# Decoder block: half of the heads' values weighted ahead of the output weights, and self-attention keys from one ternary array

## The edit

1. Heads 0 to 7 of cross-attention: `values_by_key` makes their values with the keys on partitions; `values_weighted` multiplies them by the transposed probabilities, which gives the weighted values transposed (128 channels x 128 tokens per head), even heads in one bank and odd heads in another; VectorE copies both to `oT`; `first_output` multiplies those by Wo. Heads 8 to 15 keep the old way (`second_output`). Both sum into one bank.
2. The keys of self-attention use one ternary array `wkT`, made like that of the values.
3. The four small products (two sequences, two halves) that give each token's scale as a column move behind the mask products.
4. The halves of Wv and of Wo are loaded in another order, and the ScalarE and VectorE read-outs follow the new lists.

```diff
-        RING = "c0 c1 c2 c3 v0 v1 v2 v3 o0 k0 k1 k2 o1 o3 o5 p1 o7".split()
+        RING = "c0 c1 c2 c3 v2 v3 n0 n1 o4 k0 k1 k2 o5 p0 p1".split()
-        LATE = "k3 o2 p0 o4 o6".split()
+        LATE = "k3 o6 u0 o7".split()
...
 # SyncE
-            for i in range(2):
+            for i in (1, 0):
                 sp.dma_start(Wv_sb[:, i * half:(i + 1) * half], Wv[:, i * half:(i + 1) * half]).then_inc(ld_wv[i], 16)
...
 # VectorE, self-attention
+            below(1)
             dve.wait_ge(cst_zero, 1)
-            signed(1, 1)
-            signed(1, 0)
+            ternary(1)
             below(2)
...
 # VectorE and ScalarE, end of cross-attention
-            late_read_out("o2")
-            late_read_out("p0")
-            late_read_out("o4")
+            late_read_out("o6")
+            late_read_out("u0")
+            dve.wait_ge(odd_mm, 1)
+            dve.tensor_copy(flat(oT[:, 1]), pair[0][:]).then_inc(odd_r, 1)
+            late_read_out("o7")
             cross_probs(1)
-            late_read_out("o6")
...
-            read("o1")
-            cross_numerators(1, 0, 3)
-            read("o3")
-            cross_numerators(1, 3, HP)
             read("o5")
+            read("p0")
+            cross_numerators(1)
             read("p1")
-            read("o7")
...
 # TensorE, new products
+            def values_by_key(b, parts=(0, 1)):
...
+                first_heads = Wv_sb[:, 0:HP * XD].rearrange("p (h q d) -> p h q d", q=2, d=XD)
+                for part in parts:
+                    n = HP // 4
+                    for q in range(2):
+                        last = pe.matmul(ring_bank(f"n{b}")[halves[q], part * n * XD:(part + 1) * n * XD],
+                                         ctxT_sb[:, halves[b]], first_heads[:, part * n:(part + 1) * n, q, :],
+                                         start=True, stop=True)
...
+            def values_weighted():
...
+                for hp in range(HP // 2):
+                    for b in range(PAIR):
+                        for q, dst in enumerate((late_bank("u0"), pair[0])):
+                            last = pe.matmul(dst[:, hp * P + b * SEQ:hp * P + (b + 1) * SEQ], v_key[halves[q], b, hp, :],
+                                             PTb[halves[q], hp, halves[b]], start=True, stop=True)
...
+            def first_output(q, first, end):
...
+                for hp in range(first, end):
+                    pe.matmul(small[:, 0:DIM], oT[:, q, hp, :], Wo_sb[:, 2 * hp + q, :], start=q + hp == 0, stop=False,
+                              skip_group_check=True)
...
 # TensorE, queries and keys of self-attention: the keys now
+            pe.wait_ge(wkT_r, 1)
+            for k in range(KT):
+                for blk in range(BLK):
+                    last = pe.matmul(at[1][:, blk * P:(blk + 1) * P], flat(wkT[:, k, blk * HPB:(blk + 1) * HPB, :]),
+                                     xqT[:, k, :], start=k + blk == 0, stop=k == KT - 1, skip_group_check=True)
...
 # TensorE, cross-attention
             keys(3)
-            values(0)
-            values(1)
-            values(2, (0,))
+            values(2)
+            values(3)
+            values_by_key(0, (0,))
...
-            values(3)
-            value_outputs(0, (0,))
+            values_by_key(1)
+            value_outputs(4, (0,))
...
-            value_outputs(1)
+            value_outputs(5)
             query_squares(1)
             cross_scores(1)
-            value_outputs(2)
             probs_by_key(0)
-            value_outputs(3)
-            value_outputs(4)
-            cross_output(0, 4)
-            value_outputs(5)
+            value_outputs(6)
+            values_weighted()
+            value_outputs(7)
+            first_output(0, 0, 4)
+            first_output(1, 0, 2)
             probs_by_key(1)
-            value_outputs(6)
-            value_outputs(7)
-            cross_output(4, 6)
-            cross_output(6, 7)
-            cross_output(7, HP)
+            first_output(1, 2, 4)
+            second_output(4, HP)
```

More of the change, by code:

```diff
@@ L106, in decoder_block @@
         below_at = sb("below_at", [P, 2])
-        minus = sb("minus", [P, 2, KT * DIM], BF16)
-        signs = sb("signs", [P, 2, 2, KT, HEADS, ROWS], BF16)
+        minus = sb("minus", [P, 3, KT * DIM], BF16)
+        signs = sb("signs", [P, 2, KT, HEADS, ROWS], BF16)
+        wkT = sb("wkT", [P, KT, HEADS, ROWS], BF16)
         wvT = sb("wvT", [P, KT, DIM], BF16)
@@ L146, in decoder_block @@
         kgT = sb("kgT", [P, HEADS, P])
-        vT = sb("vT", [P, HEADS, P])
-        VWo = sb("VWo", [P, HP, PAIR, DIM])
+        v_key = sb("v_key", [P, PAIR, HP // 2, XD])
+        vT = sb("vT", [P, HP, P])
+        VWo = sb("VWo", [P, HP // 2, PAIR, DIM])
+        oT = sb("oT", [P, 2, HP // 2, P])
         b_sum = sb("b_sum", [P, 2])
@@ L209, in decoder_block @@
             "cst_zero cst_part ident_r mask_r ident_b_r ones_r")
-        (wsum_r, wsum_half_r, wtot_mm, wtot_r, low_r, high_r, wmean_r, minus_r, signs_r, wvT_r, ptot_mm, wpT_r) = sems(
-            "wsum_r wsum_half_r wtot_mm wtot_r low_r high_r wmean_r minus_r signs_r wvT_r ptot_mm wpT_r")
+        (wsum_r, wsum_half_r, wtot_mm, wtot_r, low_r, high_r, wmean_r, minus_r, signs_r, wkT_r, wvT_r, ptot_mm, wpT_r) = sems(
+            "wsum_r wsum_half_r wtot_mm wtot_r low_r high_r wmean_r minus_r signs_r wkT_r wvT_r ptot_mm wpT_r")
         (a_st_r, a_mv_r, xc_r, a_amax_r, a_ln_r, a_sd_r, a_r0_r, a_step_r, a_nw_r, x_up_r, xq_r, a_deq_r, a_exp_r,
-         xq_tp, xqT_r, a_row_mm, a_row_r, a_both_r) = sems(
+         xq_tp, xqT_r, a_row_mm, a_both_mm, a_row_r, a_both_r) = sems(
             "a_st_r a_mv_r xc_r a_amax_r a_ln_r a_sd_r a_r0_r a_step_r a_nw_r x_up_r xq_r a_deq_r a_exp_r "
-            "xq_tp xqT_r a_row_mm a_row_r a_both_r")
+            "xq_tp xqT_r a_row_mm a_both_mm a_row_r a_both_r")
         (q_mm, k_mm, v_mm, qTa_r, kTa_r, vbd_r, s_part, s_mm, a_mx_r, Sa_r, Ea_r, pa_tp, PTa_r, pa2_tp, PTa2_r, o_mm, o_step, oq_r,
@@ L224, in decoder_block @@
         ring_full, ring_read, late_full, late_read = sems("ring_full ring_read late_full late_read")
+        odd_mm, odd_r = sems("odd_mm odd_r")
         (b_mean_r, b_st_r, b_mv_r, b_eps_r, xc2_r, xc2_tp, xc2T_r, qx_mm, qT_r, q_sq_r, q_ss_mm, q_ms_r, q_ln_r, q_r0_r,
@@ L302, in _ @@
             sp.dma_start(wp_raw[:], w_projT).then_inc(ld_wproj, 16)
-            for i in range(2):
+            for i in (1, 0):
                 sp.dma_start(Wv_sb[:, i * half:(i + 1) * half], Wv[:, i * half:(i + 1) * half]).then_inc(ld_wv[i], 16)
             sp.dma_start(g2_sb[:], g2).then_inc(ld_g, 16)
-            for j in range(2):
+            for j in range(2, CHUNKS):
                 sp.dma_start(Wo_sb[:, chunk(j), :], Wo[j]).then_inc(ld_wo[j], 16)
@@ L309, in _ @@
                 sp.dma_start(Wq_sb[:, j], Wq[j]).then_inc(ld_wq[j], 16)
-            for j in range(2, CHUNKS):
+            for j in range(2):
                 sp.dma_start(Wo_sb[:, chunk(j), :], Wo[j]).then_inc(ld_wo[j], 16)
@@ L325, in _ @@
             pool.memset(vbd[:], 0.0)
-            pool.memset(signs[:, 1, 1], 0.0)
+            pool.memset(wkT[:], 0.0)
             pool.memset(eps_col[:], LN_EPS).then_inc(cst_zero, 1)
@@ L405, in read @@
                 elif kind == "v":
-                    act.activation(flat(vT[:, chunk(i), :]), src, ACT.Copy).then_inc(ring_read, 1)
+                    act.activation(flat(vT[:, chunk(i - 2), :]), src, ACT.Copy).then_inc(ring_read, 1)
+                elif kind == "n":
+                    act.activation(flat(v_key[:, i]), src, ACT.Copy).then_inc(ring_read, 1)
                 elif kind == "k":
@@ L411, in read @@
                 elif kind == "o":
-                    act.activation(flat(VWo[:, i]), src, ACT.Copy).then_inc(ring_read, 1)
+                    act.activation(flat(VWo[:, i - 4]), src, ACT.Copy).then_inc(ring_read, 1)
                 else:
-                    act.activation(flat(PTb[:, HP // 2:HP, :]), src, ACT.Copy).then_inc(ring_read, 1)
+                    act.activation(flat(PTb[:, i * HP // 2:(i + 1) * HP // 2, :]), src, ACT.Copy).then_inc(ring_read, 1)
             def query_squares(j):
@@ L452, in _ @@
             act.activation(a_row[:], small[:, P:2 * P], ACT.Copy).then_inc(a_row_r, 1)
+            act.wait_ge(a_both_mm, 1)
             act.activation(a_both[:], small[:, 2 * P:2 * P + PAIR], ACT.Copy).then_inc(a_both_r, 1)
@@ L480, in _ @@
             read("c3")
-            read("v0")
-            read("v1")
+            read("v2")
+            read("v3")
             act.wait_ge(oq_tp, 1)
@@ L485, in _ @@
             keys_rms(0)
-            read("v2")
-            read("v3")
+            read("n0")
+            read("n1")
             act.wait_ge(xc2_tp, 1)
             act.activation(flat(xc2T[:]), small[:, 0:KT * P], ACT.Copy).then_inc(xc2T_r, 1)
-            read("o0")
+            read("o4")
             keys_rms(1)
@@ L534, in newton, with signed @@
```

(128 more changed lines are left out.)

## The program it belongs to

```python
# x (16, 64, 256), ctx (16, 64, 128); w_qkv (768, 256), w_proj (256, 256)
# Wq (256, 2048), Wk and Wv (128, 2048), Wo (2048, 256): 16 heads of 128
def bitlinear(x, w):      # x: rounded to 8 bits by token; w: rounded to -1, 0, 1 times mean(|w|)
    return act_quant(x) @ weight_quant(w).T

q, k, v = bitlinear(layernorm(x), w_qkv)             # 16 heads of 16
x = x + bitlinear(softmax(causal(q @ k.T) / 4) @ v, w_proj)

h = layernorm(x)
q, k, v = rmsnorm(h @ Wq) * gq, rmsnorm(ctx @ Wk) * gk, ctx @ Wv
P = softmax(q @ k.T / sqrt(128))                     # by head: 64 x 64
x = x + concat_heads(P @ v) @ Wo

x = x + ffn(layernorm(x))                            # base, shared low rank, 2 of 6 routed low rank
```

## Baseline

| | |
|---|---|
| time, median of 3 runs (range) | 63.64 us (63.63 to 64.16) |
| profiled execution, its own time | 63.6 us |
| its span, slowest core | 61.8 us |
| spans of the 8 cores | 60.4 to 61.8 us |
| TensorE busy | 54.0 us, 87% |
| VectorE busy | 38.1 us, 62% |
| ScalarE busy | 31.1 us, 50% |
| GpSimd busy | 13.6 us, 22% |
| chain of waits | TensorE 51%, VectorE 21%, DMA 10%, ScalarE 9% |
| DMA in | 8.17 MB, under way until about 31 us |

### Its profile

The page is one execution under the profiler, slowest core; times in us unless marked ns, Lnnn a source line. Parts: engine busy times, 40 slices in busy tenths (PEclk is TensorE's granted clock), DMA queues, the critical chain, the costliest instruction groups (busy, mean ns, idle before and its releaser), DMA issues.

```text
span 61.8 us, 1520 instructions; the slowest of 8 cores (60.4 to 61.8 us)
## 1 busy us (share of the span) xinstructions
PE 54.0 (87%) x575; PEld 38.8 (63%) x575; DVE 38.1 (62%) x117; ACT 31.1 (50%) x92; POOL 13.6 (22%) x37
## 2 busy tenths in 40 slices
PE   2999439997989999999999999999999999979520
PEld 0334024966857799766999999869558566328200
DVE  4779049826795998789964247447954503387650
ACT  5334242270589526776264565997299353063200
POOL 6882000000007886009429000000000000000400
PEclk9999999999999999999999999999999999999999
DMA  0775899889999999999300000000000000000002
GB/s 0 167 119 191 299 348 285 211 156 316 414 398 361 339 321 316 345 297 304 127 1 5 0 11 0 0 0 11 0 0 0 0 0 0 0 0 0 0 0 85
DMA packets 3302, 8.38 MB, mean 136 GB/s; under 512 B 496, under 2 KB 1120, under 8 KB 3296
## 3 DMA queue, kind: packets, MB, share of 16 engines
q1 hardware_dynamic: 3296, 8.30, 43.3%
HBM read 8.17 MB, written 0.13 MB: 134 GB/s over the span
## 4 chain that ended last, share of the span: by engine, by line
PE 51%; DVE 21%; DMA 10%; ACT 9%; issue 3%; SPq 2%; DVEq 0%; ACTq 0%
PE bank L923 12%; DMA w_raw<-w_selfT 10%; PE bank L911 7%; ACT Pb L431 5%; PE bank L932 3%; PE bank L991 3%; PE bank L894 3%; PE bank L964 3%; PE bank L856 3%; PE bank L1021 2%; PE bank L879 2%; DVE Pb L771 2%; DVE wpT L559 2%; PE bank L942 2%; PE bank L1048 1%
## 5 line engine op out<-in xcount | busy, mean ns | idle before, releaser
L856 PE MATMUL bank<-warm_in 128*128 128x512 bf16 x30 | 8.9, 451 | 1.2 <-DVE warm_in L601 1.2
L911 PE MATMUL bank<-Wo_sb,vT 128*64 128x256 f32 x64 | 8.4, 387 | 0.0
L352 POOL TENSOR_TENSOR k_sq<-k_tok 128x512 f32<-128x512 f32 x4 | 4.7, 1189 | 14.7 <-ACT k_tok L404 14.7
L923 PE MATMUL bank<-xc2T,Wq_sb 128*128 128x128 f32 x64 | 7.9, 276 | 0.0
L923 PEld LDWEIGHTS bank<-xc2T,Wq_sb 128*128 128x128 f32 x64 | 7.5, 192 | 0.4 <-issue 0.4
L431 ACT ACTIVATE Pb<-bank,b_shift,q_ss 128x64 f32<-128x64 f32 x16 | 6.3, 409 | 1.2 <-DVE b_shift L763 1.2
L856 PEld LDWEIGHTS bank<-warm_in 128*128 128x128 bf16 x30 | 3.2, 113 | 5.6 <-issue 2.8
L376 POOL TENSOR_TENSOR x2b<-x,bias_sb 128x256 f32<-128x256 f32 x1 | 0.7, 722 | 23.6 <-DVE gate L831 23.6
L911 PEld LDWEIGHTS bank<-Wo_sb,vT 128*64 128x64 f32 x64 | 4.2, 136 | 2.1 <-issue 0.7
L359 POOL TENSOR_TENSOR k_tok<-k_tok,k_ss 128x512 f32<-128x512 f32 x4 | 4.1, 1040 | 5.5 <-DVE k_ss L534 5.5
L739 DVE COPY qT<-bank 128x512 f32<-128x512 f32 x4 | 2.8, 692 | 3.7 <-PE bank L923 3.7
(11 more groups left out here) (184 smaller groups left out, 98.6 us busy)
## 6 DMA issues: line engine op xcount, KB each, us to landing
Wo_sb<-Wo SPq DMA_DIRECT2D x4, 512.0 KB, 14.4
Wq_sb<-Wq SPq DMA_DIRECT2D x4, 512.0 KB, 14.7
Wk_sb<-Wk SPq DMA_DIRECT2D x2, 512.0 KB, 7.4
Wv_sb<-Wv SPq DMA_DIRECT2D x2, 512.0 KB, 11.5
w_raw<-w_selfT SPq DMA_DIRECT2D x3, 256.0 KB, 5.7
ffn_sb<-ffn_w SPq DMA_DIRECT2D x1, 374.0 KB, 16.6
wp_raw<-w_projT SPq DMA_DIRECT2D x1, 256.0 KB, 8.5
bias_sb<-ffn_bias SPq DMA_DIRECT2D x1, 131.0 KB, 15.7
```

The lines of the kernel that those rows point to most:

```text
L352: pool.tensor_tensor(k_sq[:, chunk(j), :], k_tok[:, chunk(j), :], k_tok[:, chunk(j), :], ALU.mult).then_inc(k_sq_r, 1)
L856: pe.matmul(to[:], warm_in[:, 0:P], warm_in[:], start=True, stop=True)
L911: last = pe.matmul(dst[halves[q], b * DIM:(b + 1) * DIM], vT[:, 2 * hp + q, halves[b]], Wo_sb[:, 2 * hp + q, :], start=True, stop=True)
L923: last = pe.matmul(at[j % 2][:, q * P:(q + 1) * P], Wq_sb[:, j, k, q * XD:(q + 1) * XD], xc2T[:, k, :], start=k == 0, stop=k == KT - 1)
```

## Expected

TensorE was taken as the limit from cross-attention's queries on; around 10 to 15 us the chain ran through TensorE and key scaling. Gains of 0.6 - 0.15 + 0.5, about 0.95 us, gave 62.7 us, range 62.1 to 63.5.

## Timing with the edit

Run time went down by 0.54%.

| | before | after |
|---|---|---|
| time, median of 12 runs each (range) | 63.64 us (63.42 to 65.91) | 63.53 us (63.10 to 68.64) |
| ratio after / before, 95% interval | | 0.9946 (0.992 to 0.9971) |
| profiled execution, its own time | 63.6 us | 63.66 us |
| its span, slowest core | 61.8 us | 61.9 us |
| spans of the 8 cores | 60.4 to 61.8 us | 60.7 to 61.9 us |

A forecast was written before the change was run, and what follows sets the result against it.

The forecast's parts named there:

- Front: Self-attention keys: one ternary array, eight key products for sixteen, column scales moved; scores start about 0.6 us earlier.
- Middle: Values by key take the place of removed values; the second set costs perhaps 0.15 us more.
- Last stage: Cross-attention behind the second scores: removed work less wait, weighted and full products, about 1.1 us gained; 0.5 us taken.
- Weighted products: Last stage: sixteen products added, as many records as a score call, 1.1 us if the two row halves overlap.
- dearer case: Last stage: weighted products with row halves in sequence, 1.8 us, estimated from eight query products of twice the width.
- Removed work: Last stage: four value outputs (4.2 us) and half of the 3.8 us of output products leave, together 6.1 us.
- Eight full products: Last stage: eight added output products of 256 columns at 0.43 us each, 3.5 us.
- A bare wait for the first probabilities: Last stage: one removed value output had filled this wait; some 0.4 us of it is now bare.
- Copies of the weighted values: Last stage: VectorE's copies may show, so 0.5 us is taken of a gain of about 1.1 us.
- strongest way to slower: Row halves in sequence (+0.7 us), two VectorE copies exposed (0.7 us each), front's gain lost: 64.4 us; chance of slower 0.06.

## Looking back

### Why the prediction missed its size

The forecast was about 0.95 us (62.7 us, range 62.1 to 63.5, faster by over 1% the likeliest); measured were 63.53 us and a gain of 0.34 us (0.54%). The main cause: the sixteen weighted products, which multiply the values of heads 0 to 7 by the probabilities ahead of the output weights, took 1.93 us where 1.1 us was forecast, because each of their records loads 128 weight columns; with only 64 loaded they took 1.08 us. The direction was right, but by luck in part: the work on cross-attention, the larger part of the change, made the kernel slower, and only the self-attention part made it faster. By stage, the part up to the first query product of cross-attention came out 0.22 us better than forecast (0.67 against 0.6 - 0.15 us), and the last stage, from the second scores to the read of the output, 0.84 us worse.

**Front: right.** The forecast was that making the self-attention keys ternary in one array, halving their products and moving the column scales would start the scores 0.6 us earlier. They started 0.70 us earlier, counted from the start of the sum over the last self-attention weights, and 0.67 us of it reached the first query product. Some 0.32 us of the 0.70 is the column scales, which no longer stand ahead of the key products, and 0.39 us the halved key products; these are readings of the traces, as no run has only one of the two. The self-attention part alone took 62.85 us against 63.50 us, ratio 0.9883 (0.9833 to 0.9933).

**Middle: nearly free, where 0.15 us was charged.** The values with the keys on partitions, placed where removed products had been, cost about 0.03 us: the stretch up to the first query product was 20.52 us with the cross-attention part alone and 20.49 us before.

**Last stage: the wrong sign.** The forecast for the work in cross-attention behind the second scores was 0.5 us less; it came out 0.34 us more (11.60 to 11.94 us). The cross-attention part alone took 63.96 us against 63.50 us, ratio 1.0062 (1.0028 to 1.0096). So the whole change is faster because of the self-attention part, the weighted values take half of that back, and the self-attention part does better without them (ratio 0.9883 against 0.9946). By the terms of the sum:

- *Weighted products, the step that failed.* They were priced at 1.1 us, from cross-attention scores with as many records, if the products on the upper and the lower 64 rows of the array overlap. They took 1.93 us. The scores load 64 weight columns per record and these load 128. With 64 of the 128 channels loaded they took 1.08 us and the stage was 0.85 us shorter; with 32 of the 64 tokens streamed they still took 1.91 us and the stage was 11.91 us. The trace of before had a hint: sums of squares that load 64 columns and stream one took 32 ns per record, as much as the scores (31 ns), so the price that was carried over was one of loading. The prediction had named 1.8 us as its dearer case, with the streams in sequence as its reason: the number was near, but the streams didn't set the pace. Whether they overlap when 128 columns are loaded stays open.
- *Removed work, 6.1 us* (four products of values with the output weights, and half of the output products that take the probabilities). It held 5.75 us. The sum had taken busy times of groups, in which the end of each call overlaps the start of the next; start to start, four value outputs and half of the output products are shorter. This is the second largest miss.
- *Eight full products of the weighted values with the output weights, 3.5 us.* They took 2.79 + 0.86 = 3.65 us.
- *A bare wait for the first probabilities, 0.4 us.* It was 0.35 us.
- *Copies of the weighted values, for which half of the 1.1 us that was left was kept back.* They cost nothing: in the chain of that stretch TensorE's groups follow one another from 42.76 us to 53.37 us. Without that reserve the forecast would have been further off.
- *Groups that stayed.* The sum had no term for them; they took some 0.15 us more.

The "strongest way to slower" put together streams in sequence, two exposed copies and a lost front gain, and gave 64.4 us. Its own prices come to more: the forecast of 62.7 us, with 0.7 us for the streams, 1.4 us for the two copies less the 0.6 us already kept back, and 0.6 us for the front, makes 64.8 us. The extra time of the first came true, for another reason; the other two did not happen.

### What to carry to other kernels

Price a small product by both of its sides, the weight columns it loads and the columns it streams. A row of the trace is a fair price for another product only if both agree; here each load served only 64 streamed columns, and the load was the longer one. Reordering a chain of products to save multiply work (5.75 us taken out here) is worth nothing if the new order spends it on loads and on full-width products (5.6 us put in) and on waits and shifts that the old order hid (0.5 us here). Count both in time from start to start, since busy sums of overlapping groups flatter what is removed. When one change holds two independent parts, time each alone: here 0.9883 and 1.0062 stood behind an unremarkable 0.9946.

### What the hardware showed that was not expected

Two things about float32 products of 64 rows that alternate between the upper and the lower row half, into two banks. With 64 weight columns their streams overlap: 34 ns per record of 64 streamed columns, against 56 ns, an estimate from half of a 112 ns record of 128 columns at full height. Their weight loads don't appear to: 32 loads of 128 columns kept to 60 ns each with 64 columns streamed and with 32. Halving the loaded columns also narrowed the part of the array in use to 64 columns, and no run here separates that from the load itself.
